# Banded attention: the band mask of the row maxima added by VectorE inside the maximum

### Which function is being tuned?

```python
N_HEAD, WINDOW = 16, 128
scale = 1.0 / jnp.sqrt(jnp.float32(hd))                 # hd = 8
scores = jnp.einsum('bhqd,bhkd->bhqk', q, k) * scale
diff = idx[:, None] - idx[None, :]
allowed = jnp.abs(diff) <= WINDOW
scores = jnp.where(allowed[None, None, :, :], scores, -1e30)
attn = jax.nn.softmax(scores, axis=-1)
ctx = jnp.einsum('bhqk,bhkd->bhqd', attn, v)
```

### What was edited?

The mask matmul of the maxima goes. For a masked head VectorE runs one combined operation instead of the reduction: it adds the mask of fp32 (`m.far_f`, in SBUF) to the bank, writes the sum to one of three SBUF buffers, and delivers the maximum over the row. A wait keeps a buffer from being written again before the operation three units back is done. The mask matmuls of the second pass stay, and the unmasked attention keeps its reduction.

```diff
+        masked = sb("masked", [P, 3, 3 * P]) if head.MASKED else None
...
             def take_max(t, u):
-                last = nc.tensor.matmul(bank, qs[t.s][0:ROWS, qt * P:(qt + 1) * P], ks[t.s][0:ROWS, keys],
-                                        start=True, stop=not head.MASKED)
-                if head.MASKED:
-                    last = mask_sides(bank, mask)
-                last.then_inc(max_ready, 1)
+                nc.tensor.matmul(bank, qs[t.s][0:ROWS, qt * P:(qt + 1) * P], ks[t.s][0:ROWS, keys],
+                                 start=True, stop=True).then_inc(max_ready, 1)
...
             def reduce_max(t, u):
-                _, keys, _ = head.max_unit(u)
+                _, keys, mask = head.max_unit(u)
+                bank = max_bank(t, u)[:, 0:keys.stop - keys.start]
                 dve.wait_ge(max_ready, t.j * U + (u + 1))
-                to = part_max if U > NT else top
-                nc.vector.tensor_reduce(to[:, u:u + 1], max_bank(t, u)[:, 0:keys.stop - keys.start],
-                                        AX.X, ALU.max).then_inc(max_taken, 1)
+                if head.MASKED:
+                    if not (t.is_at(0) and u < 3):
+                        dve.wait_ge(max_taken, t.j * U + (u - 2))
+                    nc.vector.tensor_tensor_reduce(out=masked[:, (t.c * U + u) % 3, mask], in0=bank, in1=m.far_f[:, mask], scale=1.0,
+                                                   scalar=-BIG, op0=ALU.add, op1=ALU.max, accum_out=top[:, u:u + 1]
+                                                   ).then_inc(max_taken, 1)
+                else:
+                    nc.vector.tensor_reduce(part_max[:, u:u + 1], bank, AX.X, ALU.max).then_inc(max_taken, 1)
```

More of the change, by code:

```diff
@@ L1244, in take_max @@
             def take_max(t, u):
-                qt, keys, mask = head.max_unit(u)
+                qt, keys, _ = head.max_unit(u)
                 bank = max_bank(t, u)[:, 0:keys.stop - keys.start]
```

### Where does the old version spend its time?

How to read it: one execution, slowest core, us unless ns; L and a number is a source line. 1 busy time by engine, 2 the same in 40 slices (tenths; PEclk the granted TensorE clock), 3 DMA queues, 4 the chain that set the end, 5 groups by cost and what they waited for, 6 DMA issues and landing times. The chain is left out here.

```text
span 2308.2 us, 40333 instructions
## 1 busy us (share of the span) xinstructions
PE 1949.1 (84%) x11494; PEld 957.3 (41%) x11495; DVE 1459.4 (63%) x3201; ACT 1101.6 (48%) x2109; POOL 576.9 (25%) x625
## 2 busy tenths in 40 slices
PE   3698299999999999998499569999779539997785
PEld 3355112333232223222355354554555326665553
DVE  4666488888888788881566674442544537774443
ACT  2233417777677677778233423333333416665333
POOL 1454200000000000000255326666157400000365
PEclk7799659999999999999599789999799759998998
DMA  7011300000000000000011100000411121100013
GB/s 251 24 36 35 99 21 11 11 12 17 18 12 12 12 12 22 11 1 1 25 35 35 51 1 1 1 1 1 148 33 44 50 97 45 52 34 20 17 46 83
DMA packets 64085, 82.88 MB, mean 36 GB/s; under 512 B 10268, under 2 KB 49820, under 8 KB 63388
## 3 DMA queue, kind: packets, MB, share of 16 engines
q1 hardware_dynamic: 51803, 59.06, 7.8%
q0 software_dynamic: 9984, 20.47, 3.3%
q10 hardware_dynamic: 2112, 1.05, 0.2%
HBM read 58.28 MB, written 21.76 MB: 35 GB/s over the span
## 5 line engine op out<-in xcount | busy, mean ns | idle before, releaser
L1358 DVE TENSOR_REDUCE full_part_max<-ps 128x1 f32<-128x512 f32 x1024 | 635.3, 683 | 102.5 <-PE ps L1251 101.2
L1344 ACT ACTIVATE full_p<-ps 128x512 f32<-128x512 f32 x1024 | 538.9, 601 | 268.6 <-PE ps L1264 266.6
L1251 PE MATMUL ps<-full_ks,full_qs 72*128 72x512 bf16 x1024 | 403.7, 402 | 25.4 <-DMA full_ks<-ones_bf 25.4
L1264 PE MATMUL ps<-full_qs,full_ks 75*128 75x512 bf16 x1024 | 385.8, 387 | 9.7 <-issue 5.3
L1277 PE MATMUL ps<-full_p,full_vh 128*32 128x512 f32 x2048 | 276.2, 612 | 0.8 <-ACT full_p L1344 0.7
L1264 PEld LDWEIGHTS ps<-full_qs,full_ks 75*128 75x128 bf16 x1024 | 97.9, 98 | 315.3 <-ACT full_p L1344 236.9
L1251 PEld LDWEIGHTS ps<-full_ks,full_qs 72*128 72x128 bf16 x1024 | 101.0, 99 | 188.9 <-DVE full_part_max L1358 90.9
L1222 POOL COPY full_vh<-xn 128x128 f32 (+1 forms) x16 | 4.6, 293 | 678.9 <-PE ps L1277 678.8
L1358 DVE TENSOR_REDUCE window_top<-ps 128x1 f32<-128x384 f32 (+1 forms) x256 | 130.8, 536 | 68.4 <-PE ps L1242 68.2
L1344 ACT ACTIVATE window_p<-ps 128x384 f32<-128x384 f32 (+1 forms) x256 | 117.9, 480 | 112.2 <-PE ps L1242 107.6
L1749 POOL TENSOR_TENSOR wide_total<-wide_total,wide_p 128x512 f32<-128x512 f32 x112 | 142.9, 1276 | 71.4 <-ACT wide_p L1847 65.0
(11 more groups left out here) (542 smaller groups left out, 3252.8 us busy)
## 6 DMA issues: line engine op xcount, KB each, us to landing
full_qs<-parts_scratch SPq DMA_DIRECT2D x48, 96.0 KB
full_ks<-parts_scratch SPq DMA_DIRECT2D x16, 288.0 KB
window_qs<-parts_scratch SPq DMA_DIRECT2D x48, 96.0 KB
window_ks<-parts_scratch SPq DMA_DIRECT2D x16, 288.0 KB
L_w<-in_L_ffn_W SPq DMA_DIRECT2D x2, 2048.0 KB, 13.7
L_b<-in_L_ffn_b SPq DMA_DIRECT2D x2, 2048.0 KB, 11.7
parts_scratch<-full_in_parts SPq DMA_DIRECT2D x6, 512.0 KB, 5.1
xn_scratch<-xn SPq DMA_DIRECT2D x12, 256.0 KB, 2.3
```

The source lines that it names most:

```text
L1251: last = nc.tensor.matmul(bank, qs[t.s][0:ROWS, qt * P:(qt + 1) * P], ks[t.s][0:ROWS, keys], start=True, stop=not head.MASKED)
L1264: last = nc.tensor.matmul(bank, ks[t.s][:, kt * P:(kt + 1) * P], qs[t.s][:, queries], start=True, stop=not head.MASKED)
L1344: nc.scalar.activation(p[:, ring, p_cols], exp_bank(t, v)[:, 0:queries.stop - queries.start], ACT.Exp, scale=w.scale).then_inc(exp_ready, 1)
L1358: nc.vector.tensor_reduce(to[:, u:u + 1], max_bank(t, u)[:, 0:keys.stop - keys.start], AX.X, ALU.max).then_inc(max_taken, 1)
```

### How long did it take before?

| | before |
|---|---|
| median of three runs | 2311.94 us |
| the profiled execution's own time | 2310.06 us |
| its span | 2308.2 us |
| mean granted TensorE clock | 0.906 |
| PE (TensorE matmul) busy | 1949.1 us, 84% |
| DVE (VectorE) busy | 1459.4 us, 63% |
| ACT (ScalarE) busy | 1101.6 us, 48% |
| maxima of the banded attention (L1358) | 1883 to 2084 us, 256 of them |

### What was expected?

TensorE bounds the banded attention before, VectorE after: fifteen heads falling from 12.65 to 11.55 us save 16.5 us, less 2 us for the maxima ahead of the first scores, about -14 us. Forecast 2298 us, range 2286 to 2321.

### Did it help?

The edit saved 1.0% of the run time.

The changed kernel takes 2288.36 us (median of four runs, 2285.13 to 2290.47). The ratio to the kernel before is 0.9895, with a 95% interval of 0.9876 to 0.9914: 24 us less, 20 to 29 by the interval. The profiled span went from 2308.2 to 2283.3 us.

The account below looks back on a forecast made before the run.

Parts of the forecast that it names:

- The saving on TensorE: Banded attention: dropping the maxima's mask matmuls, 0.11 us each, frees 1.65 us per head, leaving TensorE needing 11.0 us.
- fifteen heads at one pace: Banded attention: fifteen heads each go from 12.65 to 11.55 us, so 16.5 us fall away.
- The price of the accumulated maximum: VectorE's combined operation: an estimated 80 ns to deliver the maximum, plus 8 ns for the form, 1.4 us per head.
- VectorE's own need: VectorE per head before the change: 10.15 us without its waits for maxima, leaving room for 53 ns more per maximum.
- VectorE becomes the limit: Banded attention after the change: VectorE needs 11.55 us per head against TensorE's 11.0, so it sets the pace.
- The maxima ahead of the first scores: Start of the banded attention: VectorE already paces these maxima, so they get slower, costing 2 us.
- The other side: Slower kernel: accumulator read costs 175 ns more per maximum, VectorE needs 13.1 us per head, 2323 us; chance of slower 0.20.
- the low end of its range: 2286 us: VectorE's price unchanged, so that TensorE's whole saving counts.

### Why was the prediction right, and where its sum missed?

**The main cause.** The kernel is 24 us faster because TensorE, the limit of the banded attention before and after, no longer runs the mask matmuls of the maxima. A head fell from 12.71 to 11.11 us. Fourteen such stretches give 22.5 us, the first head, partly at a granted clock of 0.50, gives 0.7, and the maxima ahead of it 0.9, together the 24 us of the stage. With the mask matmuls taken away and VectorE's plain reduction kept, the kernel took 2287.54 us against 2288.36 for the full change; with the mask added by both engines it took 2313.64 us, ratio 0.9996 (0.9978 to 1.0014) to the kernel before. So the gain is TensorE's time, and VectorE's new operation brings none of it that the runs can tell.

**The saving on TensorE: right.** The prediction took 0.11 us for a mask matmul from the starts of its neighbours, not the 273 ns of its record, and got 1.65 us per head. With the mask matmuls taken away and nothing in their place a head took 11.06 us, which is 1.65 less; the full change measured 1.60. The prediction counted fifteen heads at one pace; fourteen shrank by 1.60 each and the first by 0.7.

**The price of the accumulated maximum: the step that missed.** The prediction estimated 80 ns for delivering the maximum of the row, and 8 for reading a second tensor, 88 in all. The combined operation follows itself after 0.478 us, and the plain reduction, measured with its input ready, after 0.464: 14 ns for both. The change does add an instruction, a read of the accumulator of 81 ns, but its record starts together with the next pass and delays it by no more than these 14 ns. The Trainium skill, "VectorE: DVE Perf Modes", section "Two Vector instructions with no wait between them", says that an operation that also writes out its accumulator is two instructions, the main one and a read. The trace agrees on the two instructions, and adds that a second instruction need not be a second price.

**VectorE's own need: too high, so that its room was too small.** The prediction took VectorE's need as the head's length less its waits, 10.15 us, and had 53 ns of room per maximum before VectorE would be the limit. With an operation of 0.20 us added to each maximum, on top of the 14 ns of the combined one, VectorE was the limit at 12.56 us per head, which puts its need with the plain reduction at an estimated 9.1 us and the room at (11.0 - 9.1) / 16 = 0.12 us. The gap of 1 us is in the main overlap: a maximum's record lasts 554 ns, but when the next is ready that one starts 464 ns later. Before the change the next was often not ready: the reductions of a run of four started 0.55 us apart, at TensorE's pace, so that the last 90 ns of each were counted as work though they could be covered. In one head the runs of 5, 2, 4, 2 and 3 maxima took 8.15 us together, and 7.59 with the mask matmuls away; the rest of the gap lies by inference in the last reduction of each run, ahead of a wait. The same section of the Trainium skill says that a held instruction starts only when every earlier Vector instruction has finished. The passes of the opening run start before that, 0.478 us from start to start at a record of 0.55 us, so they were not held in this sense.

**"VectorE becomes the limit": it did not.** The forecast rested on this step: VectorE at 11.55 us per head. It failed through the two terms above, and took both: with the price alone put right VectorE would have needed 10.15 + 16 x 0.014 = 10.4 us, with its need alone 9.1 + 1.4 = 10.5, each under TensorE's 11.0. TensorE was busy 59.88 of 60 us after the change, VectorE still waited 15.3 us for maxima in 120, and a head took 11.11 us. Even at the assumed price VectorE would not have been the limit throughout: with an addition of 8 columns ahead of each combined operation, 78 ns more and so 92 over the plain reduction, a head took 11.35 us and the kernel 2295.74 us. A fifth of the added work was paid (0.24 of 1.25 us per head), though 92 ns are less than the room of 0.12 us. TensorE's idle time, 1.3 us in 60, lay wholly ahead of the turn of the negated maxima, where it waited 0.26 us per head for VectorE's negation. So the room is an average, and a short chain that goes from one engine to the other can be late before it is used up.

**The maxima ahead of the first scores: wrong side.** The prediction had VectorE pace them and charged 2 us. From the first maximum to the first negation it took 8.39 us before, at 0.53 us from one reduction to the next, but 7.29 with the mask matmuls away and the reduction kept: it was TensorE, at a granted clock of 0.50 (1.2 GHz), that paced them. After the change VectorE does, at 0.478 us, and it takes 7.50 us, 0.9 us less instead of 2 more.

**The other side.** The strongest way to a slower kernel, an accumulator read that costs 175 ns more per maximum, put a head at 13.1 us and the kernel at 2323 us, which is above the top of the prediction's own range. The mechanism is real, but did not occur here, and its sum started from the same need that was 1 us too high. With an operation of 0.20 us added to each maximum, more than this price, TensorE did wait for VectorE, but a head took 12.56 us and the kernel 2316.32 us, ratio 1.0010 (0.9994 to 1.0025): the saving was lost, and hardly more.

In sum the forecast of 2298 us had the direction and TensorE's term right, and missed 10 us through VectorE's terms: 6.6 us because the fifteen heads, not running at VectorE's pace, gave 23.1 us and not 16.5, and 2.9 at the maxima ahead of the first scores. The mechanism that came is the one that the prediction named only for the low end of its range, TensorE's whole saving with VectorE as quick as before, and this is why the range held the time.

### What carries over to other kernels?

Cost an operation by the time from its start to the next one's start in a run where its input is ready, not by its record's length. Before moving work from the limiting engine to one with idle time, find the second engine's need in that way, since here its idle time understated the room. Look also at the places where the limiting engine waits for the second one in a chain, as here at the turn of the negated maxima, since they lose time before the room is used up. When the receiving engine has room, the gain is nearly the whole time that the limiting engine sheds (here 1.60 of 1.65 us per head), and the run to make first is the one with the work removed and nothing put in its place: it gives the bound of the move, which here was reached within what can be measured.

### What did the runs show of the hardware?

An accumulator read of VectorE, 73 to 86 ns in its record, started with the next pass in the changed kernel, and the pitch of 0.478 us was constant over the opening run of sixteen. An addition of 8 columns that waits for nothing has a record of 159 ns on average but holds VectorE for only 0.08 us, and one of 128 columns 282 ns and 0.20 us. The combined pass read its mask from SBUF and its scores from PSUM and wrote 384 fp32 columns back to SBUF, at 14 ns more than a reduction that reads PSUM alone.
